# First scores behind four maxima tiles, the other maxima inside the slots of pair 0, gate guards in slot 5

## The edit

The prologue makes four maxima tiles of pair 0 instead of eight, and a fifth and sixth around the first scores; the rest, and four tiles of pair 1, are made in slots 0 to 3 of pair 0, two tiles in slots 0, 1 and 3. The low halves and V of pair 1 are made after the first four reductions, their projections go to the `ps_o` banks, and the wait for them stands before the first `weigh`. The layer norm statistics of pair 2 come ahead of the reductions. The restacking of pair 1's low halves follows the first row of maxima. The guards move, unchanged, into slot 5 of pair 0.

```diff
+        def units_ahead(p, c):
+            if p.no == 0 and c < 4:
+                q = p.at(1)
+                return (((p, 1, 2), (p, 1, 3)), ((q, 0, 0), (q, 0, 1)), ((q, 0, 2),), ((q, 0, 3), (q, 1, 0)))[c]
+            unit = unit_ahead(p, c)
+            return (unit,) if exists(unit[0], 0) else ()
...
             restack(Pair(0, 0))
-            restack(Pair(0, 1))
+            restack(Pair(0, 1), ("q_hi", "k_hi"))
             m_rows(Pair(0, 0), 0)
+            restack(Pair(0, 1), ("q_lo", "k_lo"))
...
# VectorE
+            def gate_signs():
+                (the guards of both gates, unchanged, 13 operations)
             def body(p):
                 for c in range(SLOTS):
+                    if c == 5 and p.no == 0:
+                        gate_signs()
...
-                    unit = unit_ahead(p, c)
-                    if exists(unit[0], 0):
+                    for unit in units_ahead(p, c):
                         mx_reduce(*unit)
+                    if c == 0 and p.no == 0:
+                        m_split(p, 1)
...
-                    if c in (2, 6) and exists(p, 1):
+                    if c in (3 if p.no == 0 else 2, 6) and exists(p, 1):
                         m_split(p.at(1), c // 4)
...
-            q_lo(1, Pair(0, 1), "q", ps_b[:, :])
-            q_lo(1, Pair(0, 1), "k", bank_s[1])
-            v_copy(Pair(0, 1), bank_s[0])
+            dve.wait_ge(s["x_loaded"], 2 * DMA)
+            ln1_stats(Pair(1, 0))
+            ln1_rest(Pair(1, 0))
             for c in range(4):
                 mx_reduce(Pair(0, 0), 0, c, early_mx(c))
             m_split(Pair(0, 0), 0)
-            dve.wait_ge(s["x_loaded"], 2 * DMA)
-            ln1_stats(Pair(1, 0))
-            for c in range(4):
-                mx_reduce(Pair(0, 0), 1, c, early_mx(c))
-                if c == 0:
-                    ln1_rest(Pair(1, 0))
-            m_split(Pair(0, 0), 1)
-            mx_reduce(Pair(0, 1), 0, 0)
-            (the guards)
+            q_lo(1, Pair(0, 1), "q", ps_b[:, :])
+            q_lo(1, Pair(0, 1), "k", ps_o[0][:, :])
+            v_copy(Pair(0, 1), ps_o[1][:, :])
+            mx_reduce(Pair(0, 0), 1, 0)
+            mx_reduce(Pair(0, 0), 1, 1)
...
# TensorE
             def turn_max(p, h):
...
+                elif p.no == 0:
+                    pe.wait_ge(s["ht_done"], 2)
...
             def body(p):
                 for c in range(SLOTS):
-                    unit = unit_ahead(p, c)
-                    if exists(unit[0], 0):
+                    units = units_ahead(p, c)
+                    for unit in units[:1]:
                         maxima(*unit)
...
-                    if c == 0:
+                    if c == (0 if p.no else 1):
                         turn_max(p, 1)
...
+                    if c == 0 and p.no == 0:
+                        pe.wait_ge(s["klo_done"], 2)
+                        pe.wait_ge(s["v_copied"], 2)
                     weigh(p, c)
+                    for unit in units[1:]:
+                        maxima(*unit)
+                    if c == 1 and p.no == 0:
+                        turn_x(p.at(2))
...
-            project(Pair(0, 1), "k", bank_s[1])
-            project_v(Pair(0, 1), bank_s[0])
-            pe.wait_ge(s["klo_done"], 2)
-            pe.wait_ge(s["v_copied"], 2)
+            project(Pair(0, 1), "k", ps_o[0][:, :])
+            pe.wait_ge(s["rwT_copied"], 1)
+            project_v(Pair(0, 1), ps_o[1][:, :])
             for c in range(4):
                 maxima(Pair(0, 0), 0, c, early_mx(c), 1)
             turn_max(Pair(0, 0), 0)
-            for c in range(4):
-                maxima(Pair(0, 0), 1, c, early_mx(c), 1)
-            maxima(Pair(0, 1), 0, 0, ahead=1)
-            pe.wait_ge(s["mx_reduced"], SLOTS)
-            pe.wait_ge(s["rwT_copied"], 1)
+            maxima(Pair(0, 0), 1, 0, ahead=1)
+            pe.wait_ge(s["mx_reduced"], 4)
             scores(Pair(0, 0), 0)
+            maxima(Pair(0, 0), 1, 1)
             each_pair(pe, body)
```

More of the change, by code:

```diff
@@ L413, in _, with restack @@
                 load_x(h, 2, PAIRS, 2)
-            def restack(p):
+            def restack(p, parts=("q_hi", "q_lo", "k_hi", "k_lo")):
                 for src, dst, ready, reps in (("q_hi", QS, "qhi_done", (0, 2)), ("q_lo", QS, "qlo_done", (1,)),
                                               ("k_hi", KS, "khi_done", (0, 1)), ("k_lo", KS, "klo_done", (2,))):
+                    if src not in parts:
+                        continue
                     sp.wait_ge(s[ready], p.no + 1)
@@ L975, in shared_low @@
                     dve.tensor_tensor(w[:, 1, :], act_g[k][:, :], w[:, 0, :].bitcast(F32), ALU.subtract).then_inc(s["split_low"], 1)
+            def gate_signs():
+                chain = 1
+                for k in (GA, GB):
+                    dve.wait_ge(s["mod_chain"], chain)
+                    dve.tensor_scalar(gate_sign[:, :], mods[:, k, :], 0.0, 2.0, ALU.is_ge, ALU.mult).then_inc(s["mod_chain"], 1)
+                    dve.scalar_tensor_tensor(gate_mag[:, :], mods[:, k, :], -1.0, mods[:, k, :], ALU.mult, ALU.max)\
+                       .then_inc(s["mod_chain"], 1)
+                    dve.wait_ge(s["mod_chain"], chain + 2)
+                    dve.tensor_scalar(gate_mag[:, :], gate_mag[:, :], 0.25, None, ALU.max).then_inc(s["mod_chain"], 1)
+                    dve.wait_ge(s["mod_chain"], chain + 3)
+                    dve.scalar_tensor_tensor(mods[:, k, :], gate_sign[:, :], 1.0, gate_mag[:, :],
+                                             ALU.subtract, ALU.mult).then_inc(s["mod_chain"], 1)
+                    chain += 4
+                dve.wait_ge(s["mod_chain"], chain)
+                dve.tensor_scalar(ga_bo[:, :], mods[:, GA, :], b_in["wo"][:, 0:1], None, ALU.mult).then_inc(s["mods_ready"], 1)
+                dve.wait_ge(s["gb_chain"], 1)
+                dve.tensor_scalar(gb_sign[:, :], gb_row[:, :], 0.0, 2.0, ALU.is_ge, ALU.mult).then_inc(s["gb_chain"], 1)
+                dve.scalar_tensor_tensor(gb_mag[:, :], gb_row[:, :], -1.0, gb_row[:, :], ALU.mult, ALU.max).then_inc(s["gb_chain"], 1)
+                dve.wait_ge(s["gb_chain"], 3)
+                dve.tensor_scalar(gb_mag[:, :], gb_mag[:, :], 0.25, None, ALU.max).then_inc(s["gb_chain"], 1)
+                dve.wait_ge(s["gb_chain"], 4)
+                dve.scalar_tensor_tensor(gb_row[:, :], gb_sign[:, :], 1.0, gb_mag[:, :], ALU.subtract, ALU.mult).then_inc(s["gb_chain"], 1)
             def body(p):
                 for c in range(SLOTS):
+                    if c == 5 and p.no == 0:
+                        gate_signs()
                     if c == 1 and p.no == 2:
@@ L1462, in _ @@
             hi(Pair(0, 1), "q", ps_b[:, :])
-            hi(Pair(0, 1), "k", bank_s[1])
+            hi(Pair(0, 1), "k", ps_o[0][:, :])
             m_copy(Pair(0, 0), 0)
@@ L1735, in body @@
                         scores(p.at(1), 0)
-                    if c == 0:
+                    if c == (0 if p.no else 1):
                         turn_max(p, 1)
                     if exists(p, 2):
-                        if c == 1:
+                        if c == 1 and p.no:
                             turn_x(p.at(2))
```

## What the kernel has to compute

```python
mod = (silu(c) @ wmod).reshape(16, 6, 1, 128)
sa, ca, ga, sb, cb, gb = (mod[:, i] for i in range(6))
ga = (2 * (ga >= 0) - 1) * maximum(abs(ga), 0.25)      # the guards of the gates
gb = (2 * (gb >= 0) - 1) * maximum(abs(gb), 0.25)
h = layernorm(x) * (1 + ca) + sa
q, k, v = (two linear layers each of h, split in 8 heads of 16)
attn = softmax(q @ k.T / 4)                            # per head, 256 x 256
x = x + ga * (linear(attn @ v))
h = layernorm(x) * (1 + cb) + sb
x = x + gb * (shared_swiglu(h) + routed_swiglu(h, top 2 of 7))
```

## The kernel as it stood

| | |
|---|---|
| time, median of 3 | 527.18 us (525.22 to 529.52) |
| the profiled execution: time, span | 527.84 us, 526.1 us |
| mean granted TensorE clock | 0.959 |
| TensorE (PE) busy | 470.6 us, 89% |
| VectorE (DVE) busy | 336.7 us, 64% |
| ScalarE (ACT) busy | 224.4 us, 43% |
| first and last exp of the attention | 45.3 us, 222.5 us |

### One profiled run, no edit

The page is one execution under the profiler, slowest core; times in us unless marked ns, Lnnn a source line. Parts: engine busy times, 40 slices in busy tenths (PEclk is TensorE's granted clock), DMA queues, the critical chain, the costliest instruction groups (busy, mean ns, idle before and its releaser), DMA issues.

```text
span 526.1 us, 11175 instructions
## 1 busy us (share of the span) xinstructions
PE 470.6 (89%) x3558; PEld 371.6 (71%) x3559; DVE 336.7 (64%) x856; ACT 224.4 (43%) x384; POOL 232.9 (44%) x420
## 2 busy tenths in 40 slices
PE   2756999999999999997999997999999999999940
PEld 2533555465656555576778887999999999999940
DVE  5568668787888798376765754444544444554467
ACT  3211665766566666764244532323323333332300
POOL 8505113354478656785377100334433433443340
PEclk9975899999999999999999999999999999999995
DMA  3836303153041401216941117677777777777595
GB/s 106 243 123 223 122 4 123 65 139 128 28 142 45 158 28 63 104 46 210 306 113 46 37 39 273 242 250 283 283 278 263 256 285 288 260 265 284 200 318 192
DMA packets 56907, 90.23 MB, mean 172 GB/s; under 512 B 8667, under 2 KB 34322, under 8 KB 56722
## 3 DMA queue, kind: packets, MB, share of 16 engines
q1 hardware_dynamic: 48134, 72.11, 38.7%
q0 software_dynamic: 4736, 10.05, 6.2%
q10 hardware_dynamic: 4000, 7.61, 4.4%
HBM read 21.72 MB, written 13.08 MB: 66 GB/s over the span
## 4 chain that ended last, share of the span: by engine, by line
PE 47%; DVE 6%; issue 1%; ACT 1%; ACTq 1%; DVEq 0%
PE ps_b L1929 13%; PE ps_mx L1901 10%; PE ps_s L1901 10%; PE ps_s L1838 6%; PE ps_mx L1814 3%; PE ps_o L1814 3%; PE ps_o L1893 2%; DVE y_in L1304 1%; DVE x L1293 1%; DVE y_in L1301 1%; ACTq L1505 1%; DVE hid_s L1115 1%; DVE tok_s L969 0%; DVE x_all L1268 0%; ACT act_g L1473 0%
## 5 line engine op out<-in xcount | busy, mean ns | idle before, releaser
L715 POOL DMA_INDIRECT results<-x_all x76 | 73.9, 973 | 144.2 <-DVE x_all L1268 132.1
L1529 ACT ACTIVATE act_g<-ps_mx 128x512 f32<-128x512 f32 x76 | 45.5, 598 | 110.9 <-PE ps_mx L1901 110.1
L1262 DVE TENSOR_TENSOR hid<-act_g,ps_s 128x512 f32<-128x512 f32 x76 | 52.2, 687 | 61.0 <-ACT act_g L1529 34.8
L784 DVE TENSOR_REDUCE mx<-ps_mx 128x4 f32<-128x1024 f32 x60 | 73.1, 1218 | 17.3 <-PE ps_mx L1618 17.3
L1353 ACT ACTIVATE probs<-ps_s 128x1024 f32<-128x1024 f32 x64 | 65.4, 1022 | 39.3 <-PE ps_s L1649 38.8
L661 POOL DMA_INDIRECT rows_sorted<-x_all,pos x64 | 65.1, 1017 | 26.2 <-issue 16.6
L1929 PE MATMUL ps_b<-w_down,hid 128*128 x608 | 74.2, 275 | 0.9 <-DVE x_all L1268 0.9
L1901 PE MATMUL ps_mx<-rowsT,h2T 128*128 128x256 f32 x456 | 69.3, 287 | 2.6 <-DVE rowsT L1255 2.1
L1929 PEld LDWEIGHTS ps_b<-w_down,hid 128*128 128x128 f32 x608 | 70.8, 192 | 1.1 <-issue 1.1
L1668 PE MATMUL ps_o<-probs,V 128*32 128x256 f32 x512 | 69.8, 393 | 0.0
L1901 PE MATMUL ps_s<-rowsT,h2T 128*128 128x256 f32 x456 | 65.9, 279 | 0.0
(11 more groups left out here) (277 smaller groups left out, 714.2 us busy)
## 6 DMA issues: line engine op xcount, KB each, us to landing
h2T<-w_gate SPq DMA_DIRECT2D x38, 512.0 KB
h2T<-w_up SPq DMA_DIRECT2D x38, 512.0 KB
x_all<-rows_sorted SPq DMA_DIRECT2D x38, 130.0 KB, 2.3
y_in<-results SPq DMA_DIRECT2D x8, 512.0 KB, 9.1
QS<-split_q_hi SPq DMA_DIRECT2D x14, 256.0 KB
KS<-split_k_hi SPq DMA_DIRECT2D x14, 256.0 KB
x<-in_L_attn_x_dram SPq DMA_DIRECT2D x1, 2048.0 KB, 8.5
h2T<-h2c SPq DMA_DIRECT2D x8, 256.0 KB, 2.7
```

Of the source, the lines that this page charges most:

```text
L715: pool.indirect_dma_start(results, bass.IndirectOffsetOnAxis(ap=rows_in[k][:, m, ID_COL:ID_COL + 1].bitcast(U32), axis=0), y_rows[k][:, m, ...
L784: dve.tensor_reduce(mx[h][:, c // 2, :].rearrange("p (e g) -> p e g", e=2)[:, :, 2 * (c % 2):2 * (c % 2) + 2], bank, AX.X, ALU.max)\
L1262: dve.tensor_tensor(hid[par][:, 2 * h:2 * h + 2, :].rearrange("p c t -> p (c t)"), act_g[h][:, :], up_ps[h], ALU.mult)\
L1529: act.activation(act_g[h][:, :], gate_ps[h], ACT.Silu).then_inc(s["silu_done"], 1)
```

## On the chip

Change in run time: +0.47%.

The changed kernel takes 529.08 us (median of 22 runs, 525.72 to 531.67) against 526.15 us (22 runs) for the kernel before: ratio 1.0047, 95% interval 1.0026 to 1.0068. By the ratio it is slower by about 2.5 us; the two medians are 2.9 us apart. The profiled execution took 529.82 us, its span is 528.1 us, its mean granted clock 0.956.

The account below looks back on a forecast made before the run. No single engine bounds it: TensorE mostly waits for VectorE until the first scores, then is full. Gains of 4.5, 3 and about 1.5 us, minus about 4 and 2, give 3 us gained: 524.2 us, between 520.8 and 528.3.

Parts of the forecast that it names:

- Where the time is decided: Pair 0: TensorE mostly waits for VectorE until the first scores at 44.43, then is full, so time won by then lasts.
- First scores 4.5 us earlier: Prologue: 1.32 us wait dropped, row of maxima out at about 37.2, first scores near 39.9 instead of 44.43.
- Minus 4 for the tiles in the slots: Slots 0, 1 and 3: five maxima tiles and reductions return through one bank, costing about 4 us.
- Plus 1.5 for an earlier full clock: Pair 0's slots: denser work brings full clock back earlier, one slot at 2.75 instead of 4.18, about 1.5 us gained.
- Guards: plus 3 in slots 0 and 1, minus 2 in slot 5: Gates' guards, 3.05 us of VectorE, move to slot 5: 3 us gained where they left, about 2 us lost there.
- The other side: Pair 0: TensorE waits on reductions, half clock lasts a slot or two longer, guards stall slot 5 by 3 us; 529 us.

## Review

### Why the prediction was wrong

I had forecast 524.2 us and a gain of 3 us; the kernel became 0.47% slower, 529.08 us against 526.15 us. Main cause: the maxima tiles taken out ahead of the first scores cost more in the slots of pair 0 than they had cost before them. With the tiles alone put back (and the small steps that follow them), and the rest of the change kept, the ratio to the kernel before fell from 1.0047 to 0.9961: 4.5 us. In the profiles of these two the tiles in the slots cost about 4 us of waits for reductions and, as an estimate, 5 us of work at a lower clock, beside TensorE's own time for them, which was all that I had priced.

- **Where the time is decided** (before TensorE is full, and what is won there lasts): right. From the ninth exp to the last both kernels take the same, 153.14 and 153.16 us. The lead or loss at the ninth exp was carried on.
- **First scores 4.5 us earlier**: right in kind, 6.71 us in the profile. Of that 2.82 us is the earlier start of the first tile: the wait of 1.3 us that fell away, and projections that happened to run at full clock (2.4 GHz) where the other profile had 0.66; that part is luck. Behind the first tile the way to the first scores is 3.89 us shorter, where 3.2 us were forecast, since the row of maxima took 2.06 us from its issue to the scores and not 2.7. VectorE's reductions have one price everywhere, 1.21 to 1.23 us. The Trainium skill, "VectorE: DVE Perf Modes", section "The perf-mode tier table (the rule you actually need)", has `tensor_reduce` in the slowest mode only, whatever it reads; the trace agrees in so far as the reduction costs the same at every place.
- **Minus 4 for the tiles in the slots**: this is the step that failed. I priced five tiles as TensorE work, 0.8 us each at half clock (1.2 GHz), and let VectorE's reductions run beside it. Two of the five run around the first scores, and only three come back as second tiles of slots 0, 1 and 3. Even so, with the tiles put back, the stretches from the first to the ninth exp took 21.68 us instead of 31.70: 10.0 us, not 4. Of these, TensorE waited 3.8 us more in slots 0 to 5, which I had put at nothing; it was busy for 7.5 us longer, of which the three tiles are only 2.4; and it waited 1.3 us less behind the guards. With TensorE kept at full clock up to slot 4 by unread matmuls ahead of the slots, the same comparison gives 26.38 against 20.49 us, still 5.9 us, with 4.1 us more waits. The reason for the waits: with one bank, a slot's second tile stands behind the product with V, and the next slot's tile waits 1.3 to 1.4 us for its reduction before the scores can run. Ahead of the slots two banks alternate, and there is nothing behind the tiles for them to hold up but the first scores.
- **Plus 1.5 for an earlier full clock**: this failed too, and had the wrong sign. The clock was at 0.66 over slot 3, where the kernel before had 1.00, and it fell a second time, in slot 5 (0.61). By the estimate above, some 5 us of the 10.0 are work at a lower clock. The earlier full clock did come where the tiles stayed ahead of the slots: with only the guards moved, slot 2 ran at 1.00 instead of 0.50. Cutting most of slot 3's second tile went with a full clock in slot 5, but won only 0.88 us over slots 4 to 7. The Trainium skill, "TensorE: Matmul & The Clock Gate", section "What's actually happening", says that the array runs at half rate by default and activity lifts it, and that the point of the change differs from run to run. The traces agree: the stretch with pair 1's projections ran at 0.66, 0.70 and 1.00 in three profiles, and over 22 runs of the changed kernel the time went from 525.72 to 531.67 us as the mean clock went from 0.966 to 0.953.
- **Guards: plus 3 in slots 0 and 1, minus 2 in slot 5**: near in size. Moved alone, they gave 2.78 us in slots 0 to 3, of which 1.81 is the earlier full clock in slot 2, and cost 1.5 us, in slot 6, where TensorE met the late reduction; by the runs 0.9997 (0.9969 to 1.0025), nothing measurable.
- **The other side**: I had named waits on the reductions, a longer half clock and a guard stall, at 529 us. That is nearly the measured time and the first two of its mechanisms; the guards' stall of 3 us in slot 5 didn't come in the changed kernel, whose slot 6, where the guards end, is 0.3 us longer (3.10 instead of 2.76). I gave slower by over 1% 0.04, and the result lies within 1%; but the likeliest time was 4.9 us off, because the round trip of tile, reduction and next tile, which I had named, entered the sum only as TensorE's own time, and the clock as a gain.

What stays open: how large each part is over many runs. The profiles are single executions. From the first tile to the ninth exp they put the tiles' net cost at 6.67 us, and at 2.31 us with TensorE filled; the runs give 0.86% (4.5 us) and 0.77% (4.1 us), with intervals too wide to tell the two apart. Two banks for the second tiles were not tried, so that a second bank would take the waits away is argued and not shown.

### What to carry to other kernels

Work moved from a prologue into a loop body is not priced by the busy time of its engine alone, but also by the round trip it adds on the loop's own resource (here tile, reduction, next tile in one buffer) and by what the longer loop then costs at a lower clock. An earlier first iteration is worth only what is left of it where the loop reaches its steady pitch, so measure the lead at that point. A move off one stretch and onto another should be tried apart from its companions: here the part that was kept (the later low halves and the guards) was faster by 0.39%, and the tiles ate it twice over.

### What the runs showed of the hardware

With the nine tiles ahead of the slots, a few unread matmuls that keep TensorE from idling between dependent steps moved the ratio by 0.5% (0.9961 to 0.9911, intervals that just overlap). The granted clock then stayed at 1.00 from 30 to 50 us, where it had been 0.84, 0.50, 0.50 and 0.75 in stretches of 5 us. In the changed kernel they moved it by 0.6% (1.0047 to 0.9988, intervals that don't touch). In the kernel before they stopped ahead of a later idle stretch, the clock fell again (0.52 from 45 to 50 us), and the ratio was 0.9981 (0.9954 to 1.0008), which can't be told from no gain.

A slot in which TensorE was busy for 3.79 of 5.21 us ran at half clock throughout. In the changed kernel the clock fell right behind a slot with TensorE busy for 3.18 of 4.55 us, in the same kernel with unread matmuls right behind one with 3.21 of 4.57 us; in both it had idled 1.32 us at a time. But idle spells of that length alone don't decide it: with the unread matmuls the clock stayed at 1.00 through waits of 1.32 and 1.41 us in slots 0 and 1, and with the tiles put back it stayed at 1.00 through a slot with TensorE busy for 2.83 of 4.27 us.
